# The first GCN stage of a two-layer graph network kernel: begun at the first collected accumulator, with two buffers of transposed x1 and three y banks

## What was changed

The stage's first transposes wait only for the accumulator that they read, and the output halves for the bank that they write. VectorE makes the low parts of W1 (gw1lo) after the first x1 tile, one block ahead of x1Tlo(0) and five behind x1 tile 1; before, all six stood ahead of the stage. The degree vector is written by VectorE in tile 3 (svec) and transposed in tile 7 (sRow), and no longer ahead of the stage. x1Thi and x1Tlo have two buffers each, y has the banks 6, 7, 4 in turn, and waits and order go by halves of a tile. TensorE runs the products of tile 0 in two parts, those with the high part of W1 first (y_high, then y_low). The statistics of each half follow its sum at once, in the last normalisation too. The row of ones in o2T is set by GpSimd, and the value that chooses the branch (is_wide) is loaded earlier on three engines.

The diff, without empty lines, eight columns to the left:

```diff
...
 h2x = at("h2x", [P, T, H2, C2 + 1], F32, R_T1)
-x1Thi = at("x1Thi", [P, KD, P], F32R, R_T1 + 6144)
-x1Tlo = at("x1Tlo", [P, KD, P], F32R, R_T1 + 9216)
+x1Thi = [at("x1Thi_a", [P, KD, P], F32R, R_T1 + 6144), at("x1Thi_b", [P, KD, P], F32R, R_WP + 6144)]
 hpre = at("hpre", [P, 3, 512], F32, R_MASK + KD * D * 4)
...
 gb2b = at("gb2b", [P, D], F32, cur[0])
+x1Tlo = [at("x1Tlo_a", [P, KD, P], F32R, R_T1 + 9216), at("x1Tlo_b", [P, KD, P], F32R, cur[0])]
 vkey = small("vkey", [P, WC, 2], I16)
...
 def acc_bank(hp, b):
     return (0, 1, 2, 3, 4, 6, 7)[(5 * hp + b) % 7] if hp < H1 else b
+def y_bank(n):
+    return (6, 7, 4)[n % 3]
 def wide_counts(eng):
...
             pool.tensor_tensor(block_k, block_k, identf[:, :], ALU.add).then_inc(wu_plus, 1)
+    pool.wait_ge(dn_ps, 4 * T)
+    pool.memset(o2T[HC:HC + 1, :, 1, :], 1.0).then_inc(ones_row, 1)
 @block.vector
 def _(v):
...
     for hp in range(H1):
         head(hp, hp + 1 if hp + 1 < H1 else None, hp - 1 if hp else None)
+        if hp == 0:
+            is_wide = wide_counts(v)
     collect(H1 - 1)
...
     for hp in range(H1, H1 + H2):
...
     collect(H1 + H2 - 1)
-    v.memset(o2T[HC:HC + 1, :, 1, :], 1.0).then_inc(ones_row, 1)
-    v.wait_ge(row_ps, 2 + H1 + H2)
-    vstep(v.tensor_copy(svec[:, 0:T], sqd[:, :]))
-    v.tensor_tensor(svec[:, VLO:VLO + T], sqd[:, :], svec[:, 0:T].bitcast(F32), ALU.subtract).then_inc(vec_ready, 1)
-    v.wait_ge(gw1_in, 16)
-    for c in range(KD):
-        v.wait_ge(gw1_hi, c + 1)
-        v.tensor_tensor(gw1lo[:, c, :], gw1[:, c, :], gw1hi(c, 0, D).bitcast(F32), ALU.subtract).then_inc(gw1_lo, 1)
+    def first_weight_low(c0, c1):
+        for c in range(c0, c1):
+            v.wait_ge(gw1_hi, c + 1)
+            v.tensor_tensor(gw1lo[:, c, :], gw1[:, c, :], gw1hi(c, 0, D).bitcast(F32), ALU.subtract).then_inc(gw1_lo, 1)
+    def half_stats(q, x, k):
+        return v.bn_stats(stats[:, q, k, :], x[:, k * HALF:(k + 1) * HALF])
     def norm_tail(q, x, var_sem, sd_sem, dst, done):
-        for k in range(2):
-            last = v.bn_stats(stats[:, q, k, :], x[:, k * HALF:(k + 1) * HALF])
-        vstep(last)
         v.bn_aggr(mv[:, q, :], stats[:, q, :, :]).then_inc(var_sem, 1)
...
     v.wait_ge(att_used, (H1 + H2) * T)
-    def low_parts(q, y, bank, scale, hi_out, done):
-        for k in range(2):
-            v.wait_ge(hi_out, 2 * q + k + 1)
-            v.scalar_tensor_tensor(ylo(q, k * HALF, (k + 1) * HALF), ps[:, bank(k), 0:HALF], scale[:, q:q + 1],
-                                   y(q, k * HALF, (k + 1) * HALF), ALU.mult, ALU.subtract).then_inc(done, 1)
+    def low_part(q, k, y, bank, scale, hi_out, done):
+        v.wait_ge(hi_out, 2 * q + k + 1)
+        v.scalar_tensor_tensor(ylo(q, k * HALF, (k + 1) * HALF), ps[:, bank, 0:HALF], scale[:, q:q + 1],
+                               y(q, k * HALF, (k + 1) * HALF), ALU.mult, ALU.subtract).then_inc(done, 1)
     def first_end(counts, y):
         steps = n_own[0]
-        def count_tile(q):
-            v.tensor_copy(counts[:, q, :], ct[:, q, :]).then_inc(ct32_ready, 1)
+        def count_tiles(q0, q1):
+            for q in range(q0, q1):
+                v.tensor_copy(counts[:, q, :], ct[:, q, :]).then_inc(ct32_ready, 1)
         def x1_tile(q):
             for k in range(2):
...
                 v.tensor_tensor(xo, ps[:, k, 0:HALF], xo, ALU.add).then_inc(o_out, 1)
-            v.wait_ge(o_out, 2 * q + 2)
+            for k in range(2):
+                v.wait_ge(o_out, 2 * q + k + 1)
+                last = half_stats(q, xs[:, q, :], k)
+            vstep(last)
             norm_tail(q, xs[:, q, :], xv_ready, xsd_ready, xs[:, q, :], x1_ready)
+        def x1t_low(q):
+            if q >= 2:
+                v.wait_ge(y_ps, 2 * (q - 2) + 2)
+            for k in range(2):
+                v.wait_ge(x1t_out, 2 * q + k + 1)
+                v.tensor_tensor(x1Tlo[q % 2][:, 3 * k:3 * k + 3, :], ps[:, 2 + k, 0:HALF].rearrange("p (k n) -> p k n", k=3),
+                                x1Thi[q % 2][:, 3 * k:3 * k + 3, :].bitcast(F32), ALU.subtract).then_inc(x1tlo_out, 1)
+        def y_low(q, k):
+            need = ((3 * D * 4 // 3) * min(q + 1, YA) - 1) // (2 * NP) + 1
+            v.wait_ge(ct32_ready, need)
+            low_part(q, k, y, y_bank(2 * q + k), dinv, y_out, ylo_out)
         v.wait_ge(x_added, 2 * T)
         x1_tile(0)
-        count_tile(0)
-        count_tile(1)
-        for q in range(T):
+        first_weight_low(0, 1)
+        x1t_low(0)
+        x1_tile(1)
+        first_weight_low(1, KD)
+        x1t_low(1)
+        count_tiles(0, 2)
+        y_low(0, 0)
+        x1_tile(2)
+        count_tiles(2, 3)
+        y_low(0, 1)
+        for q in range(1, T):
+            y_low(q, 0)
             if q + 1 < T:
-                x1_tile(q + 1)
+                x1t_low(q + 1)
             if q + 2 < T:
-                count_tile(q + 2)
-            if q > 0:
-                v.wait_ge(ct32_ready, min(q + 3, T))
-                low_parts(q - 1, y, lambda k: 6 + k, dinv, y_out, ylo_out)
-            for k in range(2):
-                v.wait_ge(x1t_out, 2 * q + k + 1)
-                v.tensor_tensor(x1Tlo[:, 3 * k:3 * k + 3, :], ps[:, 2 + k, 0:HALF].rearrange("p (k n) -> p k n", k=3),
-                                x1Thi[:, 3 * k:3 * k + 3, :].bitcast(F32), ALU.subtract).then_inc(x1tlo_out, 1)
-        low_parts(T - 1, y, lambda k: 6 + k, dinv, y_out, ylo_out)
+                x1_tile(q + 2)
+            if q + 2 < T - 2:
+                count_tiles(q + 2 + (q > 4), q + 3 + (q > 3))
+            if q == 3:
+                v.wait_ge(row_ps, 2 + H1 + H2)
+                vstep(v.tensor_copy(svec[:, 0:T], sqd[:, :]))
+                v.tensor_tensor(svec[:, VLO:VLO + T], sqd[:, :], svec[:, 0:T].bitcast(F32), ALU.subtract).then_inc(vec_ready, 1)
+            if q == 6:
+                count_tiles(T - 1, T)
+            y_low(q, 1)
         v.wait_ge(gcn_in, 16)
...
         for q in range(T):
...
                 for c in range(KD):
...
                     v.tensor_tensor(gw2lo[:, c, :], gw2[:, c, :], gw2hi[:, c, :].bitcast(F32), ALU.subtract).then_inc(gw2_lo, 1)
-        for q in range(T):
-            low_parts(q, y, lambda k: (6, 7, 0, 1)[(2 * q + k) % 4], dinv2, y2_out, y2lo_out)
+        for n in range(2 * T):
+            low_part(n // 2, n % 2, y, (6, 7, 0, 1)[n % 4], dinv2, y2_out, y2lo_out)
         taken, n_own[0] = n_own[0] - steps, steps
         return taken
-    is_wide = wide_counts(v)
     with v.If(is_wide > 0):
...
                                    xs[:, q, k * HALF:(k + 1) * HALF], ALU.mult, ALU.add).then_inc(f_out, 1)
-        v.wait_ge(f_out, 2 * q + 2)
+            v.wait_ge(f_out, 2 * q + k + 1)
+            last = half_stats(q, ybuf[:, q % NYB, :], k)
+        vstep(last)
         norm_tail(q, ybuf[:, q % NYB, :], fv_ready, fsd_ready, ybuf[:, q % NYB, :], f_ready)
...
     for hp in range(H1):
         head(hp, hp + 1 if hp + 1 < H1 else None)
+        if hp == 0:
+            is_wide = wide_counts(a)
     for q in range(X2, T):
...
     def x1_transposes(q):
         for k in range(2):
             a.wait_ge(x1t_ps, 2 * q + k + 1)
-            copy(x1Thi[:, 3 * k:3 * k + 3, :], ps[:, 2 + k, 0:HALF].rearrange("p (k n) -> p k n", k=3), x1t_out)
-    def y_tile(q, ydst):
-        for k in range(2):
-            a.wait_ge(y_ps, 2 * q + k + 1)
-            copy(ydst[:, q, k * HALF:(k + 1) * HALF], ps[:, 6 + k, 0:HALF], y_out, scale=dinv[:, q:q + 1])
-    a.wait_ge(row_ps, 3 + H1 + H2)
-    copy(sRow[:, :], ps[0:VR, 5, 0:P], row_out)
+            if q >= 2:
+                a.wait_ge(y_ps, 2 * (q - 2) + 2)
+            copy(x1Thi[q % 2][:, 3 * k:3 * k + 3, :], ps[:, 2 + k, 0:HALF].rearrange("p (k n) -> p k n", k=3), x1t_out)
+    def y_half(q, k, ydst):
+        a.wait_ge(y_ps, 2 * q + k + 1)
+        copy(ydst[:, q, k * HALF:(k + 1) * HALF], ps[:, y_bank(2 * q + k), 0:HALF], y_out, scale=dinv[:, q:q + 1])
     a.wait_ge(dinv_ready, 1)
...
         def o2_transposes(q):
             a.wait_ge(o2t_ps, q + 1)
+            if q >= 2:
+                a.wait_ge(o_ps, 2 * (q - 2) + 2)
             copy(o2T[0:HC, q % 2, :, :], ps[0:HC, 5, 0:2 * P].rearrange("p (o n) -> p o n", o=2), o2t_out)
         def deviation(q):
...
         deviation(0)
-        for q in range(T):
+        o2_transposes(2)
+        x1_transposes(0)
+        deviation(1)
+        x1_transposes(1)
+        o2_transposes(3)
+        y_half(0, 0, ydst)
+        deviation(2)
+        y_half(0, 1, ydst)
+        for q in range(1, T):
+            y_half(q, 0, ydst)
             if q + 1 < T:
-                deviation(q + 1)
+                x1_transposes(q + 1)
+            if q + 3 < T:
+                o2_transposes(q + 3)
             if q + 2 < T:
-                o2_transposes(q + 2)
-            if q > 0:
-                y_tile(q - 1, ydst)
-            x1_transposes(q)
-        y_tile(T - 1, ydst)
+                deviation(q + 2)
+            if q == T - 3:
```

(106 more changed lines are left out.)

## The program it belongs to

```python
# block 1: two graph attention layers on layer_norm(x), then
combined = jnp.concatenate([x, out2], axis=-1)
x1 = _layernorm(x + combined @ Wu + bu)            # (1250, 768)
# block 2: two GCN layers, edges with self-loops, A = counts of edges between nodes
def gcn_conv(x, W, b, src, dst, n_nodes):
    h = x @ W
    deg = segment_sum(ones_like(dst), dst)
    dinv = where(deg > 0, rsqrt(deg), 0.0)
    msgs = h[src] * (dinv[src] * dinv[dst])[:, None]
    return segment_sum(msgs, dst) + b
h = relu(gcn_conv(x1, W1, b1, src, dst, n))
out = _layernorm(x1 + gcn_conv(h, W2, b2, src, dst, n))
```

## Baseline

| | |
|---|---|
| runs | 843.99, 848.27, 848.43 us; median 848.27 us |
| profiled execution | 844.9 us span, mean granted TensorE clock 0.965 |
| TensorE busy | 794.5 us, 94% of the span |
| VectorE busy | 589.5 us, 70% |
| ScalarE busy | 295.4 us, 35% |
| chain that ended last | TensorE 80%, VectorE 9%, issue 7% |
| last accumulators collected | 515.96 to 519.32 us |
| first x1 tile: normalising write starts | 529.77 us |
| first split product of y | 540.30 us |
| one pair of half statistics (bn_stats) | 1.02 us |

### Its profile

One profiled execution on the slowest core, in us unless ns is written; L12 is line 12 of the kernel. 1 busy time (PEld: TensorE's weight loads), 2 busy tenths in 40 slices (PEclk: granted clock), 3 DMA queues, 4 the chain that ended last, 5 costly groups with the idle time before them and its releaser, 6 DMA issues.

```text
span 844.9 us, 11861 instructions
## 1 busy us (share of the span) xinstructions
PE 794.5 (94%) x4286; PEld 668.6 (79%) x4286; DVE 589.5 (70%) x1211; ACT 295.4 (35%) x577; POOL 24.7 (3%) x35
## 2 busy tenths in 40 slices
PE   5899999998997999999898998899979999999997
PEld 4856666665665999999666896688878889999996
DVE  2798887885999999996997998666625632212444
ACT  4446666665433344432323452122221311111000
POOL 5100000000000400000000000000000000000000
PEclk9999999999988999999898988899999999999998
DMA  9300000000003201100002300000003000000111
GB/s 316 134 2 1 1 2 2 2 1 1 0 1 122 68 1 63 63 1 1 1 1 89 115 1 2 1 1 1 1 2 130 1 1 1 1 1 19 57 56 52
DMA packets 10541, 27.77 MB, mean 33 GB/s; under 512 B 666, under 2 KB 4076, under 8 KB 9969
## 3 DMA queue, kind: packets, MB, share of 16 engines
q1 hardware_dynamic: 10480, 26.97, 9.2%
HBM read 23.09 MB, written 3.88 MB: 32 GB/s over the span
## 4 chain that ended last, share of the span: by engine, by line
PE 80%; DVE 9%; issue 7%; ACT 2%; DMA 1%; SPq 1%; DVEq 0%
PE ps L1090 77%; DVE att L639 2%; DVE att L675 2%; PE ps L1179 1%; DMA edges<-in_dst 1%; DVE out L662 1%; PE ps L1200 1%; PE ps L1233 1%; PE ps L1383 1%; DVE scrap1b L521 0%; DVE h2x L662 0%; DVE stats L726 0%; DVE mx L521 0%; PE ps L1365 0%; DVE scrap L521 0%
## 5 line engine op out<-in xcount | busy, mean ns | idle before, releaser
L1090 PE MATMUL ps<-g,att 128*128 128x193 f32 x800 | 133.6, 331 | 6.1 <-DVE att L639 6.1
L1090 PEld LDWEIGHTS ps<-g,att 128*128 128x128 f32 x800 | 132.9, 193 | 6.9 <-issue 6.7
L956 ACT ACTIVATE att<-att,ssrc 128x1250 f32<-128x1250 f32 x60 | 80.2, 1338 | 93.1 <-DVE att L675 92.9
L639 DVE SCALAR_TENSOR_TENSOR att<-att,ct 128x1250 f32<-128x1250 f32 x60 | 88.0, 1468 | 7.9 <-ACT att L956 7.7
L675 DVE SCALAR_TENSOR_TENSOR att<-uB,s 128x1250 f32<-128x1250 f32 x60 | 91.1, 1523 | 0.0
L1090 PE MATMUL ps<-wp,xT 128*128 128x388 f32 x240 | 87.5, 502 | 0.8 <-ACT xT L900 0.8
L1090 PE MATMUL ps<-yhi,ctr 128*128 128x384 f32 x200 | 67.7, 338 | 0.0
L739 DVE SCALAR_TENSOR_TENSOR ylo_a<-ps,dinv,yhi 128x384 fp32r<-128x384 f32 x32 | 19.0, 616 | 62.0 <-ACT yhi L828 62.0
L1090 PEld LDWEIGHTS ps<-wp,xT 128*128 128x128 f32 x240 | 42.5, 190 | 24.9 <-issue 1.0
L1090 PE MATMUL ps<-h2x,att 128*128 128x97 f32 x400 | 51.0, 293 | 4.2 <-DVE att L639 2.8
L828 ACT ACTIVATE yhi<-ps,dinv 128x384 fp32r<-128x384 f32 x40 | 22.2, 581 | 93.1 <-PE ps L1090 93.1
(11 more groups left out here) (243 smaller groups left out, 1441.5 us busy)
## 6 DMA issues: line engine op xcount, KB each, us to landing
uB<-u_dram SPq DMA_DIRECT2D x4, 1280.0 KB, 5.9
wux<-in_L_gnn_Wu SPq DMA_DIRECT2D x2, 2304.0 KB, 15.8
gw<-in_L_gnn_W SPq DMA_DIRECT2D x2, 2304.0 KB, 11.1
xs<-in_x SPq DMA_DIRECT2D x1, 3456.0 KB
out<-ybuf SPq DMA_DIRECT2D x9, 384.0 KB, 2.3
w<-in_L_gnn_W SPq DMA_DIRECT2D x2, 1152.0 KB, 7.0
w2x<-in_L_gnn_W SPq DMA_DIRECT2D x1, 576.0 KB, 7.5
wuo<-in_L_gnn_Wu SPq DMA_DIRECT2D x1, 576.0 KB
```

The source lines that it names most:

```text
L639: v.scalar_tensor_tensor(a, a, HUGE, ct[:, q, 0:N], ALU.min, ALU.mult).then_inc(att_ready, 1)
L956: a.activation(at_, at_, ACT.Exp, bias=ssrc[:, h, q:q + 1]).then_inc(att_exp, 1)
L1090: return t.matmul(o, lhsT, rhs, start=start, stop=stop, **kw)
```

## Forecast, written ahead of the run

The prediction took TensorE to bound this part of the kernel, with gains only at the stage's two ends. It summed 4 + 3.2 + 0.5 = 7.7 us and predicted 840.5 us, between 835 and 846.

## Timing with the edit

Change in run time: -1.5%.

The kernel after takes 835.17 us (median of 4 runs, 830.65 to 836.56), the kernel before 848.12 us (median of 4). The ratio is 0.9849, with a 95% interval of 0.9814 to 0.9884: 13 us faster. The profiled execution of the kernel after spans 828.9 us, that of before 844.9 us.

What follows compares the result with a forecast made beforehand.

Steps and rivals of the forecast that it cites:

- 4 us at the start of the stage: Start of the stage: first products at about 528 instead of 540.3; not all 12 us stays, 4 us of gain left.
- 3.2 us at its end: End of the stage: the two waits of 1.60 us for the low part of transposed x1 go with the second buffer.
- 0.5 us at the end of the kernel: End of the kernel: one half of the last pair of normalisation statistics leaves it, about 0.5 us.
- The first split product: Start of the stage: the first products were put at about 528 instead of 540.3.
- The third output tile: Start of the stage: this tile has to be done later, 2.75 us taken off the 12 us.
- One wait for the third x1 tile: Start of the stage: one TensorE wait of about 2 us expected near 544.
- will still run at the lower clock: Start of the stage: some work still at lower clock, a deduction with no size of its own.
- a queue on VectorE: Start of the stage: the remaining five casts and second and third x1 tiles queue on VectorE; no size of its own.
- The slower way: Stage's fill: TensorE waits for VectorE once per tile, clock low until about 550, ending near 853 us; chance of slower 0.04.

## Afterwards

### Why the direction was right and the gain 1.7 times the forecast

The forecast was 840.5 us, a gain of 7.7 us: 4 us at the start of the stage, 3.2 us at its end, 0.5 us at the end of the kernel. The kernel takes 835.17 us against 848.12 us. The time lies only 0.17 us above the lower end of the range of 835 to 846 us, so it is partly luck that it lies inside: one of the three terms was sized at less than half of what came.

**The main cause.** The change takes TensorE's idle times out of the start of the GCN stage, and with them the stretches in which its clock was granted at half. The stage, from the start of the last collection to the first product of y with the counts, went from 117.56 to 104.47 us. With the same 538 matmul records TensorE is idle for 7.48 us less and busy for 5.61 us less. Placed along the stage, 9.0 us of the 13.1 come at its start (3.4 us of idle time and the 5.6 us of half clock), 3.2 us at its end, and 0.9 us from a shorter gap ahead of the first product with the counts. Before, the clock was 0.50 from 519.8 to 526.6 us and again from 533.4 to 540.2 us, and both falls came in TensorE's long idle times (2.5 and 3.4 us); its mean over the first 26 us was 0.74. After, the longest wait in the stage is 1.31 us and the clock stays at 1.00.

By the Trainium skill (TensorE: Matmul & The Clock Gate, "What's actually happening"), the array's clock is gated by recent activity and has two levels, 1.2 and 2.4 GHz. This case's windows of the stage agree: they show 0.50 and 1.00, and values between only where the clock changed inside the window.

**Shown by undoing.** With TensorE's first transposes held until the last accumulator was collected, which the change did away with, the stage took 109.13 us instead of 104.70 us and the kernel 839.24 us instead of 835.67 us. (104.70 and 835.67 us are the kernel after with the small register edit that all these kernels share.) Of these 4.43 us 1.27 us are idle time, and 3.16 us are the same matmuls at half clock. With the six casts of the low part of W1 put back between the last collection and the branch, ahead of the first x1 tile, the stage took 108.34 us and the kernel 839.11 us. Undoing either part alone costs about 3.5 us of the median, and every execution of either kernel (837.55 us at least) took longer than every one of the kernel they are held against (836.8 us at most).

**Shown from the other side.** With the kernel before left as it was and matmuls that nobody reads put into its two idle times, the stage took 113.74 us instead of 117.56 us and the kernel 843.44 us instead of 847.17 us, the median of the kernel before timed beside it. VectorE's program was untouched there, and the third output tile took 2.85 us instead of 5.49 us. So the half clock was a cost of its own, not slack in a chain that VectorE led.

**The term that was mis-sized.** It is the one for the start: "I leave 4 us of gain at the start", against 9.0 us measured. Its ingredients were nearly right. The first split product was expected 12.3 us earlier and came 13.2 us earlier (11.16 us behind the stage's start against 24.34 us). The third output tile still had to be done, 2.75 us, as forecast. One wait for the third x1 tile was expected at 2 us and is 1.31 us. By the forecast's own numbers (12.3 - 2.75 - 2) some 7.5 us were there, by the measured ones (13.2 - 2.75 - 1.3) 9.1 us. Of the 7.5 us another 3.5 us were taken off without a row for them: for work that "will still run at the lower clock" and for a queue on VectorE. Beyond that one wait neither came. The clock never fell in the stage, and TensorE does the third output tile and its transposes while VectorE makes the five late casts.

**What the forecast did not name.** TensorE's gap ahead of the first product with the counts, in which it waits for nothing that the profile shows, went from 1.21 to 0.32 us. The value that chooses the branch is now loaded earlier, but no run changed that alone, and the gap was 0.6 us in both kernels above that undo a part of the change, 0.8 us in the kernel before with fillers. So a few tenths of each difference between stages are of this gap.

**The end of the stage.** Forecast 3.2 us, for two waits of 1.60 us for the low part of transposed x1. With the two buffers and the earlier transposes alone in the kernel before, both waits went and the stage became 3.48 us shorter (843.88 us against 847.58 us for the kernel). The size was right. The forecast puts it down to the second buffer; the run had the earlier transposes too, and neither was tried alone.

**The end of the kernel.** Forecast 0.5 us, from one half of the last statistics. All that lies behind the stage takes 210.91 us instead of 211.38 us, 0.47 us less; before, two statistics of 1.02 us together stood behind the last addition, now one of 0.56 us. The size was right by the traces; no run tried it alone.

**The slower way.** The forecast's path to 853 us had TensorE waiting for VectorE in each tile of the fill, with the clock low until 550. The fill has one such wait of 1.31 us and full clock, so it did not come about. Its price was also misread: 5.49 us at half clock and 2.75 us at full clock are a whole output tile of eight records, not one of its halves, and no sum led to the 853 us.

**What stays open.** The two parts that were undone cost 4.43 and 3.64 us of the stage. Whether they add up was not tried, and since both let the clock fall in the same start-up phase, they need not. Moving the degree vector out of the start, 2.5 us of waiting before, was not undone alone. Each length of a stage comes from one execution, while the medians come from 4 to 19. In every comparison the two agree within 1.1 us. But the profiled execution of the kernel after was its fastest, 4.5 us under the median, and whether the clock held through the stage in the others is not known.

### What to carry to other kernels

Price an idle time of TensorE with what runs behind it: here a wait of 1.9 us cost 4.4 us of the stage, since the matmuls that followed took twice as long. Look at the granted clock in windows of 2 us before and after, and not only at the idle time. In the kernel after waits of up to 1.31 us left the clock at 1.00, and one of 1.9 us put into it did not; but the next section shows that the length of the wait alone did not decide, so these two figures are no bounds for another kernel. When the forecast of a reordering that makes TensorE denser sets an allowance for low clock, name the wait that should bring the clock down, and leave the allowance out if there is none.

### What the runs showed of the hardware

The clock's fall did not follow the length of the idle time alone. It fell when TensorE had waited 1.9 us for the last accumulator. In the kernel before it fell after 2.1 us of idle time (517.7 to 519.8). With the casts put back between the last collection and the branch, TensorE was idle for 3.68 us, and the clock was still 1.00 when it started again at 525.95; it fell near 527.2, with TensorE busy. Windows of that kernel:

```profile
522.76:524.76 2.00, 0.00 (x0) 0.00 (x0) 2.00 (x3) 0.00 (x0) 0.00 (x0) 1.00 0.01 4
524.76:526.76 2.00, 0.81 (x3) 0.58 (x4) 2.00 (x5) 0.00 (x0) 0.00 (x0) 1.00 0.00 0
526.76:528.76 2.00, 2.00 (x6) 1.06 (x5) 1.48 (x4) 0.29 (x1) 0.00 (x0) 0.62 0.00 0
528.76:530.76 2.00, 2.00 (x8) 1.24 (x7) 0.00 (x0) 0.16 (x1) 0.00 (x0) 0.52 0.00 0
```

In the kernel before with fillers, 2.13 us of filling matmuls in the first idle time did not save the clock. They ended at 519.8, and it fell near 523.4; between the two lies a stretch of 2 us (520 to 522) with 0.75 us of work, and at the fall TensorE was busy again. What decides on the moment of the fall these runs do not settle.

With the casts inside the branch VectorE was idle for 2.41 us between the last collection and the first cast, its first instruction inside the branch, and the profile shows nothing that it waited for. With the 5.4 us of casts ahead of the branch, the first instruction behind it came with no such gap. What the time is spent on was not tried.

The kernel after seems to pay this gap too. Its first addition to xs starts at 519.32, 2.43 us after the last collection. The profile names TensorE as what ended that idle time, but the first output half, the last thing that the first addition waits for in the program, had ended at 517.52 (the four matmuls from 515.96 on). In the kernel after with only the shared register edit the idle time is 2.66 us. TensorE then waits 0.99 us for that addition. So up to 1.8 us of VectorE's time may still be had there, an estimate from these rows that no run tried.
